# Condition columns read 32 times over in the products that set up the modulation

## The edit

In every modulation group the moving operand is the four columns of `scT` repeated 32 times through a stride of zero, so 128 columns are streamed instead of 4. The results of the four blocks of outputs fill one PSUM bank, 128 columns each, and VectorE reads the first copy of the 32. Weights, order, waits and the amount that VectorE reads are as they were.

```diff
@@ VectorE, set_up_modulation
-                mod = ps[:, ln % 2, 0:16].rearrange("p (m i b) -> p m i b", m=2, b=BATCH)
+                mod = ps[:, ln % 2, :].rearrange("p (m i r b) -> p m i r b", m=2, i=KC, b=BATCH)[:, :, :, 0, :]
@@ TensorE, set_up_modulation
                 for i in range(4 * ln, 4 * ln + 4):
                     for c in range(KC):
-                        ins = mm(ps[:, ln % 2, i % 4 * BATCH:(i % 4 + 1) * BATCH], w_mod[:, c, i * P:(i + 1) * P], scT[:, c, :],
-                                 start=(c == 0), stop=(c == KC - 1))
+                        ins = mm(ps[:, ln % 2, i % 4 * P:(i % 4 + 1) * P].rearrange("p (r b) -> p r b", b=BATCH), w_mod[:, c, i * P:(i + 1) * P],
+                                 scT[:, c, :].unsqueeze(1).to_broadcast([P, P // BATCH, BATCH]), start=(c == 0), stop=(c == KC - 1))
```

## The computation

```python
def _L0_xcond_ref(x, mod, context, w_ada, b_ada, ...):     # mod: (4, 256)
    m = jax.nn.silu(mod) @ w_ada + b_ada                   # (4, 9 * 256)
    sh_msa, sc_msa, g_msa, sh_mca, sc_mca, g_mca, sh_mlp, sc_mlp, g_mlp = split(m)
    h = _ln(x) * (1 + sc_msa) + sh_msa
    x = x + _self_attn(h, w_qkv, b_qkv, w_so, b_so) * g_msa            # windows of 128 rows
    h = _ln(x) * (1 + sc_mca) + sh_mca
    x = x + _topk_cross_attn(h, context, w_q, b_q, w_kv, b_kv, w_co, b_co) * g_mca   # top 16 of 77
    h = _ln(x) * (1 + sc_mlp) + sh_mlp
    return x + _swiglu(h, w_m1, b_m1, w_m2, b_m2) * g_mlp

def _L1_xcond_ref(x_q, x_kv, t_vec, ...):
    ss_q, ss_kv = silu(t_vec) @ Wss_q + bss_q, silu(t_vec) @ Wss_kv + bss_kv
    xq, xkv = (1 + scale_q) * ln(x_q) + bias_q, (1 + scale_kv) * ln(x_kv) + bias_kv
    return x_q + cross_attention(xq @ Wq, xkv @ Wkv) @ Wp + bp
```

## The kernel as it stood

| | before |
|---|---|
| time, median of 3 | 991.32 us |
| the profiled execution's own time | 993.48 us |
| its span in the profile | 991.7 us |
| TensorE (PE) busy | 931.4 us, 94% |
| VectorE (DVE) busy | 869.5 us, 88% |
| ScalarE (ACT) busy | 743.9 us, 75% |
| GpSimd (POOL) busy | 701.0 us, 71% |
| mean granted TensorE clock | 0.981 |

### Its profile

How to read it: one execution, slowest core, us unless ns; L and a number is a source line. 1 busy time by engine, 2 the same in 40 slices (tenths; PEclk the granted TensorE clock), 3 DMA queues, 4 the chain that set the end, 5 groups by cost and what they waited for, 6 DMA issues and landing times. The chain is left out here.

```text
span 991.7 us, 32386 instructions
## 1 busy us (share of the span) xinstructions
PE 931.4 (94%) x10500; PEld 812.2 (82%) x10500; DVE 869.5 (88%) x4318; ACT 743.9 (75%) x1604; POOL 701.0 (71%) x1099
## 2 busy tenths in 40 slices
PE   6987899999999999999999999999999999998996
PEld 3775788888889898888888888888888888787884
DVE  2469999999999999999999999999999999887643
ACT  2345788888878888888878787888887887787763
POOL 1227867877777788787777777788777777666752
PEclk9679999999999999999999999999999999999999
DMA  8277200033333332223333332222333332210000
GB/s 285 61 145 136 65 18 18 15 75 74 72 71 76 77 75 51 61 56 75 76 69 72 76 76 51 63 62 67 76 72 70 76 77 52 60 37 7 6 7 18
DMA packets 205354, 66.43 MB, mean 67 GB/s; under 512 B 186520, under 2 KB 198961, under 8 KB 204546
## 3 DMA queue, kind: packets, MB, share of 16 engines
q1 hardware_dynamic: 205186, 64.35, 29.4%
HBM read 39.02 MB, written 25.30 MB: 65 GB/s over the span
## 5 line engine op out<-in xcount | busy, mean ns | idle before, releaser
L2333 PE MATMUL ps<-hT_C,w_m_sb 128*128 128x128 f32 x2048 | 256.6, 278 | 1.8 <-DVE hidden_C L1663 1.5
L2333 PEld LDWEIGHTS ps<-hT_C,w_m_sb 128*128 128x128 f32 x2048 | 243.6, 192 | 14.4 <-issue 8.2
L1032 ACT ACTIVATE silu_C<-ps,cols_sb 128x128 f32<-128x128 f32 x256 | 93.5, 366 | 120.0 <-PE ps L2333 115.5
L2344 PE MATMUL ps<-w_m_sb,hidden_C 128*128 128x256 f32 x512 | 121.1, 380 | 0.2
L1569 DVE MATCH_REPLACE8 scores_left_B<-mx_B,scores_left_B 128x77 f32<-128x77 f32 x512 | 108.4, 225 | 0.0
L1565 DVE MATCH_REPLACE8 scores_left_B<-mx_B,scores_B 128x77 f32<-128x77 f32 x512 | 108.1, 223 | 0.0
L2344 PEld LDWEIGHTS ps<-w_m_sb,hidden_C 128*128 128x128 f32 x512 | 92.7, 190 | 10.9 <-DVE hidden_C L1663 0.7
L650 POOL TENSOR_TENSOR p_B<-scores_B,mx_B 128x616 f32<-128x616 f32 x64 | 78.4, 1226 | 26.3 <-DVE mx_B L1563 24.9
L655 POOL TENSOR_TENSOR scores_D<-scores_D,mx_D 128x616 f32<-128x616 f32 x62 | 76.0, 1225 | 25.1 <-DVE mx_D L1636 25.1
L1663 DVE SCALAR_TENSOR_TENSOR hidden_C<-ps,cols_sb,silu_C 128x128 f32<-128x128 f32 x256 | 83.7, 337 | 9.7 <-ACT silu_C L1032 9.5
L1517 DVE TENSOR_REDUCE mx_A<-ps 128x8 f32<-128x1024 f32 x64 | 75.3, 1219 | 11.8 <-PE ps L2235 11.2
(11 more groups left out here) (188 smaller groups left out, 2451.7 us busy)
## 6 DMA issues: line engine op xcount, KB each, us to landing
p_turned_D<-p_blocks_D SPq DMA_DIRECT2D x100, 160.0 KB, 3.9
pT_D<-p_turned_D SPq DMA_DIRECT2D x25, 640.0 KB, 4.0
xn_turned_A<-xn_blocks_A SPq DMA_DIRECT2D x124, 32.0 KB, 2.0
xn_A<-xn_turned_A SPq DMA_DIRECT2D x31, 128.0 KB, 2.1
x_A<-in_x SPq DMA_DIRECT2D x28, 128.0 KB, 3.3
out<-y_D SPq DMA_DIRECT2D x28, 128.0 KB, 2.5
w_m_sb<-in_w_m SPq DMA_DIRECT2D x3, 1024.0 KB, 5.2
w_mod_sb<-in_w_mod SPq DMA_DIRECT2D x2, 1024.0 KB, 9.5
```

The costliest lines, as they stand in the source:

```text
L1032: sc.activation(SA[:, j, :], bank(f"C.up{j}")[:, 0:P], ACT.Silu, bias=col("bm1_a", j)).then_inc(sa_ok, 1)
L2333: ins = mm(bank(f"C.up{j}")[:, half * P:(half + 1) * P], w_m1[:, k, m:m + P], HT["C"][:, t % HT_COPIES["C"], k, :], start=(k == 0), stop=( ...
L2344: ins = mm(bank("C.dn0")[:, 0:CH], G[:, t % G_COPIES, j, :], w_m2[:, j, :], start=(j == 0), stop=(j == HJ - 1))
```

## Measured

Change in run time: -0.36%.

| | before | changed |
|---|---|---|
| median, 6 runs each | 992.17 us | 988.31 us |
| ratio of the times, 95% interval | | 0.9964 (0.9947 to 0.9981) |
| profiled execution, own time | 993.48 us | 989.77 us |
| span in the profile | 991.7 us | 988.0 us |
| mean granted TensorE clock | 0.981 | 0.996 |

The change makes the kernel faster by 0.36%, 3.9 us, where 8 us were forecast. Timed twice more, each time beside the kernel before on one chip, it took 0.9987 (0.9970 to 1.0004) and 0.9971 (0.9950 to 0.9993) of its time: the medians are 1.0 and 3.2 us apart, and the first of the two cannot be told from no gain. All comparisons are between fast executions; two slow ones among the later runs, of 1538.82 and 2106.87 us, are left out.

The account below looks back on a forecast made before the run. The prediction took TensorE, partly at half clock, to bound the pipeline fill, and VectorE, then TensorE, what follows. 9 us from the clock less about 1 us for columns gives 991.3 - 8 = 983.3 us, range 976 to 990.5.

Parts of the forecast that it names:

- That TensorE sets the pace from 30 to 66 us, and the added columns cost little: Pipeline fill: TensorE busy 33.13 of 36 us, VectorE 17.56; wide columns add 0.7 to 3.5 us for five groups.
- That the thin products let the clock fall and wide ones hold it: Pipeline fill: the 4-column stream lets TensorE's clock fall; the wide one holds it for most of the fill.
- Waits between the products: Rival for the fill: waits and transposes cause the dips, clock unchanged, about 993.5 us; chance of slower 0.10.
- That about 14 us of TensorE's time lie at half speed and 9 us of them, less 1 us for the columns, are won by 66 us: From 20 to 66 us: full clock would save 14 us; 65%, 9 us, arrives, less about 1 us for columns.
- the sum: Gain by 66 us: 9 us from the clock less about 1 us for added columns, 8 us earlier.
- That the shift reaches the end because VectorE and TensorE are nearly full from 66 us on: From 66 us on: same order, VectorE, then TensorE, nearly full, so the 8 us shift reaches the end.
- That the rest gives nothing away: After the fill, to the kernel's end: the whole 8 us lead is kept, 991.3 - 8 = 983.3 us.

## Review

### Why the prediction had the right direction and twice the size

**That TensorE sets the pace from 30 to 66 us, and the added columns cost little: right.** A group of modulation products with 128 columns takes 2.05 us at the full clock against 1.95 us for one with 4 columns, 0.1 us where 0.15 to 0.7 us had been allowed.

**That the thin products let the clock fall and wide ones hold it: right.** With all five groups wide the granted clock is 1.00 from 20 to 66 us in all three profiles of the changed kernel; it was 0.75 (20 to 30 us) and 0.64 (30 to 66 us) in the profile that the forecast was read from. With only the first group wide the falls came back behind the thin ones; with the first three wide the clock held up to the fourth, a thin one that starts at 41.7 us, and fell at 45.1 us. Waits between the products do not explain it: TensorE is idle for 4.5 us in all from 20 to 66 us in the kernel before and for 8.8 us in the changed one, 1.4 us at the longest, and there the clock held. Nor does the busy share, as one stretch of the kernel before shows (core 0: us, PE busy (x) PEld busy (x) DVE busy (x) ACT busy (x) POOL busy (x), PEclk, DMA share, GB/s):

```profile
56.00:61.00 5.00, 4.91 (x24) 4.94 (x25) 0.90 (x1) 1.39 (x4) 0.00 (x0) 0.50 1.02 161
```

TensorE is busy for 4.91 of 5.00 us at a clock of 0.50. The Trainium skill, "TensorE: Matmul & The Clock Gate", section "What's actually happening", has the clock follow how busy TensorE has been recently, with the low level as the default and as the state after idleness. The trace agrees for the fall at 72.6 us, right behind an idle time of 4.46 us from 67.8 to 72.3 us; the falls behind thin products differ, as there the engine was never idle for more than 1.2 us. What the clock gate counts in thin products is not shown. Shorter falls later in the fill, such as one at 83.0 us in the kernel before and one at 80.4 us with the table's read issued at 30.3 us, have no thin group before them, and their cause stays open.

**That about 14 us of TensorE's time lie at half speed and 9 us of them, less 1 us for the columns, are won by 66 us: right in size for that profile, with luck in the lead as a whole.** TensorE was 11.96 us earlier at 72 us. Of these, 2.98 us were won before 24 us, because the clock first rose at 11.1 instead of 18.2 us, and the sum had no term for that; the other 8.98 us, the columns' cost included, stand against the sum's 8. The extra 3 us then hid part of what was lost behind: that 7.0 us of lead were left at the first MLP product, close to the 8 forecast, is luck. And the profile had more half-speed time than most: with a mean clock of 0.981 it had 0.019 x 2 x 991.7 = 38 us at half speed, and the same program had 20 to 40 us, mean 28.5 us, in 31 other executions (clocks of 0.980 to 0.990). Profiled again unchanged, it was 4.83 us earlier at the same product and 5.60 us earlier at its first MLP product, and against this profile the changed kernel led by 6.87 us. The Trainium skill, same page and section, says that how long a kernel stays cold varies from run to run; the first rises, at 18.2 and 16.2 us in the two profiles, agree.

**That the shift reaches the end because VectorE and TensorE are nearly full from 66 us on: this step failed, and it is the main cause of the miss.** In the changed kernel TensorE is busy for only 22.56 us from 66 to 101 us, 27.29 us before. A table of rows for the second residual, read by DMA, is issued behind 12 reads of context values. SyncE's queue takes 6 to 7 us to issue those, and the whole chain starts from products that TensorE began 7.97 us earlier; so the table's read went out only 6.56 us earlier while TensorE was 11.96 us earlier. Before, GpSimd waited 0.62 us for the table and TensorE not at all; now they wait 5.23 and 4.46 us. That cut the lead from 11.96 to 7.03 us. In a second pair of profiles it went from 6.87 to 2.51 us, and a clock fall behind the wait left 0.78 us. With the table's read issued at 30.3 instead of 64.6 us, behind that of the first pair, the wait is gone and the kernel takes 985.89 us against 989.74 us for the changed kernel and 992.98 us for the kernel before on the same chip: 3.85 us more, as much as the change itself brings, and 7.1 us in all, near the 8 us forecast. With the read issued at 49.8 us, on another chip, the wait is gone too, but the kernel is only 3.85 us under the kernel before (ratio 0.9957, 0.9935 to 0.9980), no clear gain over the change alone. So the wait and the lead that it costs are shown in both, and what it costs in time is shown on one chip. The same kind of move without the wide columns gives nothing that can be told from none (ratio 0.9989, 0.9970 to 1.0007). The two limits had stood almost side by side, and the profile before had said so: 0.62 us of waiting for that table.

**That the rest gives nothing away: open.** In the first pair of profiles the lead shrank further, from 7.0 us at the first MLP product to 3.6 us at the end, all of it at TensorE's waits for the attention weights of stage D, which are written to memory and read back turned: 17.8 us of them against 13.6 us. In ten profiles with the same code there, these waits were 12.4 to 19.1 us, and that part without them 866 to 868 us each time. The two kernels furthest ahead had the fewest and the most. So this looks like scatter from one execution to the next rather than a price of being early, though ten profiles cannot exclude a weak tie: the correlation between the start of the first MLP product and the length of the rest is -0.44.

Together: typically 28.5 us at half speed instead of 38, which lowers what can be won; then 4.0 to 4.5 us of waiting for a table and a fall of the clock behind it. What arrives is 1.0 to 3.9 us in three comparisons.

### What to carry to other kernels

Where TensorE is the limit of a stage and its clock is low though it is busy, look at the products just before each fall: thin ones with a new block of weights each can be widened nearly for free, here for 0.10 us a group. Start the reading at the first product: here 3 us of the lead came from an earlier first rise, ahead of the stretches that the forecast looked at. Before counting such a gain, go through the waits of the stage behind it and note each transfer that already ends last by a few tenths of a microsecond, with its place in its queue: an order of issue that cost nothing before can be the next limit. The Trainium skill, "DMA: Bandwidth & Descriptors", section "Rules for kernel authors", advises to issue a transfer early and wait for it late; issuing this read at 30.3 instead of 64.6 us was worth 3.85 us on one chip, once the clock was held. And take a stretch with a changing clock from more than one profile, or from the mean clocks of several timed runs.

### What the runs showed of the hardware that was not expected

- The half-speed time of one unchanged program was 20 to 40 us from run to run, with spans from 984.0 to 995.9 us; over 31 runs the correlation of the two is 0.72, and a microsecond more at half speed goes with 0.35 us more of span. On two other chips it was 14 to 40 us. Not every such microsecond costs that much: one execution of the kernel before with its tables early had a mean clock of 0.944, 111 us at half speed, and took 991.01 us.
- The first rise of the clock came at 16.2 to 18.2 us in three profiles with a thin first group and at 11.0 to 14.2 us in seven with a wide one; the group starts at 8.4 to 8.8 us in all ten.
- Streaming 128 columns instead of 4 in float32 products with a new 128x128 block of weights each costs 2.05 / 16 = 128 ns against 1.95 / 16 = 122 ns a record at the full clock.
- TensorE's waits for the turned weights of stage D, which go to memory and back in the steady part, scatter by 6.7 us in sum over 24 tiles (12.4 to 19.1 us in ten profiles): more than the whole effect of the change.
